# Wide operations in the setup, and the late loads issued by SyncE in the next stage

### What is the reference?

```python
def fp4_quant_dequant(x):
    """Blockwise FP4 (E2M1) quantize + dequantize along the last dim."""
    shape = x.shape
    xb = x.reshape(shape[:-1] + (shape[-1] // BLOCK, BLOCK))
    scale = jnp.max(jnp.abs(xb), axis=-1, keepdims=True) / 6.0
    scale = jnp.maximum(scale, jnp.float32(1e-12))
    xn = xb / scale
    idx = jnp.searchsorted(_MID, jnp.abs(xn))
    q = _GRID[idx] * jnp.sign(xn) * scale
    return q.reshape(shape)

def fp4_linear(x, w):
    xq = fp4_quant_dequant(x)
    wq = fp4_quant_dequant(w)
    return jnp.einsum('bsk,nk->bsn', xq, wq)
...
H, I = (128, 352)          # w_gate, w_up: (I, H); w_down: (H, I)
```

### What does the change do?

The gate and up weights become one tile of 128 by 768, quantised in one pass; the 32 rows of each that the third chunk lacks are filled by one more load each. Scale and gate of both layers and halves are made in one pass. The LATE loads, which both queues started in the setup, are started by SyncE alone, ahead of its first store of the attention inputs.

```diff
-        w4 = [load("s_w4g", [P, 3, P], None, own=lsb), load("s_w4u", [P, 3, P], None, own=lsb)]
+        w4 = load("s_w4gu", [P, 2, 3, P], None, own=lsb)
...
-                NOW.append((tile[0:m, c, :], src[a:a + m, :]))
+                NOW.append((w4[0:m, w, c, :], src[a:a + m, :]))
+            NOW.append((w4[m:P, w, c, :], src[0:P - m, :]))
...
+        k.late_loads = LATE
...
             sp.wait_ge(cleared, 1)
-            start(sp, 0, LATE, k.late)
...
-            act.wait_ge(cleared, 1)
-            start(act, 1, LATE, k.late)
             act.wait_ge(loaded, nload)
...
-            for c, (a, m) in enumerate(FCH):
-                for w in range(2):
-                    link(quantise(nc, link, w4[w][0:m, c, :], am[0:m, 0:8], sc[0:m, 0:8], rs[0:m, 0:8],
-                                  xn[0:m, 0:P], ex[0:m, 0:P], tt[0:m, 0:P]))
-            dve.sem_inc(quant_done, 2)
+            link(quantise(nc, link, w4[:].rearrange("p w c f -> p (w c f)"), am[:], sc[:], rs[:], xn[:], ex[:], tt[:]))
+            dve.sem_inc(quant_done, 1)
...
             for l in range(2):
-                link(nc.vector.tensor_copy(k.mod[:, l, :, :].rearrange("p a b -> p (a b)"), ps_mod[:, l, 0:6 * NB]))
-                for half in range(2):
-                    scale, gt = k.mod[:, l, 3 * half + 1, :], k.mod[:, l, 3 * half + 2, :]
-                    nc.vector.tensor_scalar(scale, scale, 1.0, None, ALU.add)
-
-                    link(nc.vector.tensor_scalar(gate[:], gt, 0.0, 2.0, ALU.is_ge, ALU.mult))
-                    link(nc.vector.tensor_scalar(gate[:], gate[:], 1.0, None, ALU.subtract))
-                    link(nc.vector.scalar_tensor_tensor(size[:], gt, -1.0, gt, ALU.mult, ALU.max))
-                    link(nc.vector.scalar_tensor_tensor(gt, size[:], 0.25, gate[:], ALU.max, ALU.mult))
+                last = nc.vector.tensor_copy(k.mod[:, l, :, :].rearrange("p a b -> p (a b)"), ps_mod[:, l, 0:6 * NB])
+            link(last)
+            scale, gt = (k.mod[:].rearrange("p l (h j) n -> p j (l h) n", j=3)[:, j, :, :] for j in (1, 2))
+            nc.vector.tensor_scalar(scale, scale, 1.0, None, ALU.add)
+
+            link(nc.vector.tensor_scalar(gate[:], gt, 0.0, 2.0, ALU.is_ge, ALU.mult))
+            link(nc.vector.tensor_scalar(gate[:], gate[:], 1.0, None, ALU.subtract))
+            link(nc.vector.scalar_tensor_tensor(size[:], gt, -1.0, gt, ALU.mult, ALU.max))
+            link(nc.vector.scalar_tensor_tensor(gt, size[:], 0.25, gate[:], ALU.max, ALU.mult))
...
             for s in range(2):
                 sp.sem_inc(stored[s], nstore)
+            for tile, src in k.late_loads:
+                sp.dma_start(tile, src).then_inc(k.late, 16)
             groups(sp, lambda: None, body)
```

More of the change, by code:

```diff
@@ L170, in setup @@
         convw_x = load("s_convw_x", [P, DCONV, DIN], d["convw_x"].partition_broadcast(P), when=NOW, own=lsb)
-        w4 = [load("s_w4g", [P, 3, P], None, own=lsb), load("s_w4u", [P, 3, P], None, own=lsb)]
+        w4 = load("s_w4gu", [P, 2, 3, P], None, own=lsb)
         w4d = load("s_w4d", [P, FI], d["w4d"], when=NOW, own=lsb)
-        for tile, src in zip(w4, (d["w4g"], d["w4u"])):
+        for w, src in enumerate((d["w4g"], d["w4u"])):
             for c, (a, m) in enumerate(FCH):
-                NOW.append((tile[0:m, c, :], src[a:a + m, :]))
+                NOW.append((w4[0:m, w, c, :], src[a:a + m, :]))
+            NOW.append((w4[m:P, w, c, :], src[0:P - m, :]))
         cT = [load(f"s_cT{l}", [P, NB], d[f"cT{l}"], when=NOW, own=lsb) for l in range(2)]
@@ L179, in setup @@
         ps_t = lctx.enter_context(nc.psum_tensor("ps_t", [P, 3, 512], F32))
-        am, sc, rs = (lsb(f"s_{n}", [P, 24]) for n in ("am", "sc", "rs"))
-        xn, ex, tt = (lsb(f"s_{n}", [P, 384]) for n in ("xn", "ex", "tt"))
+        am, sc, rs = (lsb(f"s_{n}", [P, 48]) for n in ("am", "sc", "rs"))
+        xn, ex, tt = (lsb(f"s_{n}", [P, 6 * P]) for n in ("xn", "ex", "tt"))
         silu_c = [lsb(f"s_silu_c{l}", [P, NB]) for l in range(2)]
-        gate, size = lsb("s_gate", [P, NB]), lsb("s_size", [P, NB])
+        gate, size = lsb("s_gate", [P, 4, NB]), lsb("s_size", [P, 4, NB])
         loaded, soon = sem("s_loaded"), sem("s_soon")
+        k.late_loads = LATE
         k.late, cleared = sem("s_late"), sem("selm_cleared")
@@ L233, in _ @@
             last.then_inc(mod_ready, 1)
+            pe.wait_ge(quant_done, 1)
             for w in range(2):
-                pe.wait_ge(quant_done, w + 1)
                 for c, (a, m) in enumerate(FCH):
-                    last = nc.tensor.transpose(ps_t[:, w, a:a + m], w4[w][0:m, c, :], k.ident[0:m, 0:m])
-            pe.wait_ge(quant_done, 3)
+                    last = nc.tensor.transpose(ps_t[:, w, a:a + m], w4[0:m, w, c, :], k.ident[0:m, 0:m])
+            pe.wait_ge(quant_done, 2)
             for c, (a, m) in enumerate(FCH):
```

### Where does the old version spend its time?

The page is one execution under the profiler, slowest core; times in us unless marked ns, Lnnn a source line. Parts: engine busy times, 40 slices in busy tenths (PEclk is TensorE's granted clock), DMA queues, the critical chain, the costliest instruction groups (busy, mean ns, idle before and its releaser), DMA issues. The chain is left out here.

```text
span 2190.3 us, 43092 instructions
## 1 busy us (share of the span) xinstructions
PE 1900.2 (87%) x13297; PEld 1335.7 (61%) x13297; DVE 1664.8 (76%) x3502; ACT 1267.4 (58%) x2398; POOL 806.0 (37%) x716
## 2 busy tenths in 40 slices
PE   3774999999859999999999997989998998587886
PEld 2442666666547777777777775666666665354543
DVE  5664888888758777877877865788788787388886
ACT  1442666666666676677667643555555555366663
POOL 0332444344435545555555551221221121055453
PEclk9997999999969999999999998999999999699998
DMA  6565322222100000000000000000000000000000
GB/s 220 159 177 145 88 86 83 84 83 85 49 1 1 1 1 0 0 0 0 0 0 0 0 1 1 0 0 0 0 0 0 0 0 0 1 10 17 17 14 20
DMA packets 108130, 73.50 MB, mean 34 GB/s; under 512 B 13432, under 2 KB 104784, under 8 KB 107440
## 3 DMA queue, kind: packets, MB, share of 16 engines
q1 hardware_dynamic: 104344, 66.63, 10.5%
q10 hardware_dynamic: 3736, 6.25, 0.8%
HBM read 45.57 MB, written 27.26 MB: 33 GB/s over the span
## 5 line engine op out<-in xcount | busy, mean ns | idle before, releaser
L1171 POOL TENSOR_TENSOR b_hidlow<-b_hid,b_hidhigh 128x512 fp32r<-128x512 f32 x272 | 350.9, 1290 | 335.7 <-ACT b_hidhigh L1214 335.7
L898 ACT ACTIVATE a_prob<-a_t 128x512 f32<-128x512 f32 x384 | 208.4, 595 | 117.5 <-PE a_t L780 117.5
L1234 ACT ACTIVATE b_act_g<-b_g 128x512 f32<-128x512 f32 x272 | 162.3, 597 | 167.3 <-PE b_c L1127 164.4
L937 DVE TENSOR_REDUCE a_negmax<-a_s 128x4 f32<-128x1024 f32 (+1 forms) x192 | 231.7, 1219 | 23.9 <-PE a_s L759 23.9
L1345 DVE TENSOR_TENSOR b_gu<-b_act_g,b_u 128x512 f32<-128x512 f32 x256 | 174.6, 682 | 91.5 <-ACT b_act_g L1234 91.5
L713 POOL TENSOR_SCALAR_AFFINE_SELECT a_prob<-a_prob 128x512 f32<-128x512 f32 (+1 forms) x192 | 150.3, 813 | 247.0 <-DVE a_mparts L945 244.2
L1214 ACT CAST b_hidhigh<-b_hid 128x512 fp32r<-128x512 f32 x272 | 167.7, 616 | 45.0 <-DVE b_hid L1354 44.0
L1354 DVE TENSOR_TENSOR b_hid<-b_gu,b_c 128x512 f32<-128x512 f32 x256 | 174.3, 681 | 4.2
L1703 POOL TENSOR_TENSOR c_adtu<-upto,c_adt 128x512 f32<-128x512 f32 x64 | 64.7, 1042 | 259.3 <-DVE c_adt L1782 259.3
L1138 PE MATMUL b_out<-b_hidhigh,b_wdhigh 128*128 128x512 f32 x272 | 154.1, 567 | 1.4 <-POOL b_hidlow L1171 1.4
L1538 PE MATMUL c_p<-wconv,c_hpad 128*128 128x256 f32 x512 | 121.8, 387 | 0.0
(11 more groups left out here) (340 smaller groups left out, 4925.2 us busy)
## 6 DMA issues: line engine op xcount, KB each, us to landing
parts_q<-a_partq SPq DMA_DIRECT2D x128, 128.0 KB, 2.3
a_qst<-parts_q SPq DMA_DIRECT2D x128, 128.0 KB
a_kst<-parts_k SPq DMA_DIRECT2D x256, 48.0 KB
parts_k<-a_partk SPq DMA_DIRECT2D x48, 128.0 KB, 2.4
a_kst<-parts_k SPq DMA_DIRECT2D x128, 32.0 KB
out<-xT SPq DMA_DIRECT2D x16, 256.0 KB, 2.0
xT<-in_xT ACTq DMA_DIRECT2D x1, 2048.0 KB, 13.3
xT<-in_xT SPq DMA_DIRECT2D x1, 2048.0 KB, 15.8
```

The source lines that it names most:

```text
L898: nc.scalar.activation(out, src, ACT.Exp, scale=float(HD) ** -0.5).then_inc(exp_done, 1)
L937: nc.vector.tensor_reduce(out, src, X, ALU.max, negate=True).then_inc(max_done, 1)
L1171: nc.gpsimd.tensor_tensor(hidp[1][:, slot, :], hid[:, (p + s) % 2, :], hidp[0][:, slot, :].bitcast(F32), ALU.subtract).then_inc(hlow_done, 1)
L1234: nc.scalar.activation(act_g[:, (p + s) % 2, :], ps_g[(p + s) % 2][:], ACT.Silu).then_inc(silu_done, 1)
```

### What were the times without the change?

| | |
|---|---|
| median of three runs | 2190.9 us |
| profiled execution | 2192.35 us, span 2190.3 us |
| busy share of the span: PE, DVE, ACT, POOL | 87%, 76%, 58%, 37% |
| setup: VectorE's wait for NOW ends, TensorE starts the next stage | 12.47 us, 40.53 us |
| both loads of xT: issued, time to landing | 10.47 and 10.58 us; 13.3 and 15.8 us |
| DMA rate of 20 to 30, 30 to 40, 40 to 50 us | 342, 277, 0 GB/s |
| SyncE's stores in the attention inputs: first, end of the last | 59.23 us, 187.4 us |

### What was predicted before the run?

VectorE was taken to bound the setup and SyncE's stores the attention inputs. The setup ending 10.5 us earlier, less 1 us lost on SyncE, gave 9.5 us: 2181.5 us expected, between 2177.5 and 2187, with 0.84 for faster.

### What happened to the run time?

Change in run time: -0.52%.

The changed kernel takes 2179.01 us (median of five runs, 2176.03 to 2180.05) against 2190.9 us: a ratio of 0.9948, 95% interval 0.9935 to 0.9961, which of 2190.9 us is 8.5 to 14.2 us less. Its profiled execution took 2176.03 us, span 2174.3 us.

What follows compares the result with a forecast made beforehand.

Steps and rivals of the forecast that it cites:

- VectorE alone sets the end of the setup: Setup before the change: VectorE works almost without a gap from 12.5 us to the end at 40.5 us; no transfer holds it.
- One wide quantisation costs 7 us instead of 15.6: Setup, VectorE: one wide quantisation, nine operations at about 7 us, replaces six narrow ones of 15.6 us, saving 8.6 us.
- One modulation round saves 2.4 us: Setup, scale and gate: one round over four times the width takes 2.3 us instead of four rounds, saving 2.4 us.
- Two more loads delay VectorE by 0.5 us: Setup start: two more loads ahead of the wait for the first loads add about 0.5 us.
- ScalarE, no longer held, delivers its activations in time: Setup: ScalarE, no longer held while issuing late loads, delivers its activations in time; setup ends near 30 us.
- The late loads end near 49.5 us and cost SyncE 1 us: Attention inputs, SyncE: 27 loads from 30 us, with one stall like 7.03 us, end near 49.5 us; loss put at 1 us.
- One queue might move the loads at only 120 GB/s: Late loads, 4.6 MB: SyncE held to about 68 us, first stores 19 us late, about 2199 us; no separate chance given.
- A late first store would be carried to the end: Attention inputs: SyncE has no slack to recover a late first store, due near 49 us; loss put at 1 us.

### Why the prediction held, and where it was off

The main cause of the measured gain is VectorE's shorter setup: the next stage starts at 29.70 instead of 40.53 us, 10.83 us earlier, and that lead was still 10.3 us at the last stage. For 4.2 us of it the late loads also had to leave their place ahead of ScalarE's activations: with the wide operations alone the stage started at 33.91 us and the kernel took 2185.04 us, with the move of the loads alone at 40.51 us and 2190.87 us.

- *VectorE alone sets the end of the setup.* Right for the kernel before and after. With narrow operations and only the loads moved, ScalarE's activations came 12 us earlier, and the stage still started at 40.51 us (40.53 before). It would not have stayed right with the wide operations alone: VectorE then waited 4.8 us for ScalarE and TensorE.
- *One wide quantisation costs 7 us instead of 15.6.* Measured 6.96 us instead of 15.59. Two durations at two widths were enough: 0.28 us for 128 columns and 0.52 us for 352 put a reduction over 768 at 0.96 us, and it took 0.94 us. The Trainium skill, VectorE: DVE Perf Modes, The TRN2 errata, says that a VectorE instruction on SBUF data pays a fixed cost and that small tiles pay it each, and gives (N+151)/0.96 ns for an fp32 addition of two tensors; for 768 columns that makes an estimate of 957 ns, and the trace agrees: 0.96 us for each of the three operations on two tensors.
- *One modulation round saves 2.4 us.* Mis-sized: it saved 2.71 us, 4.67 to 1.96 us.
- *Two more loads delay VectorE by 0.5 us.* Measured 0.50 us (12.47 to 12.97 us), but the closeness is partly luck: with the same two loads VectorE started at 12.55 us with the wide operations alone, and at 12.83 us where ScalarE's late loads stood behind its activations. The setup's end was forecast 10.5 us earlier and came 10.83 us earlier.
- *ScalarE, no longer held, delivers its activations in time.* Right, and it was worth 4.2 us of the stage's start, which the prediction did not put a number to. With the late loads left in the setup but issued after ScalarE's activations the start was 29.56 us and the time 2179.24 us, the same as with the move. What counted was the order of ScalarE's instructions, not the stage in which the loads start.
- *The late loads end near 49.5 us and cost SyncE 1 us.* This step failed. They ended at 46.55 us, with a stall of 3.81 us where 7 had been allowed, 2.4 us before the first store at 48.93 us, which therefore did not wait for them. The stage's first store did come 0.53 us later after its start than before (19.23 against 18.70 us), but that is not the loads: with the wide operations and the loads back in the setup it came 19.51 us after the start. The first rotation product of the stage (two matmuls of 512 columns) took 1.47 us before, and 2.02 to 2.08 us with the change, with the wide operations alone and with the move alone; in the second group it took 1.12 us before and after. So TensorE reached the speed of the second group about half a microsecond later, counted from the stage's start. The granted clock of that stretch is 1.00, full speed by the profile, before and after, and the cause stays open.
- *One queue might move the loads at only 120 GB/s.* It moved 416 GB/s between 41.0 and 46.5 us. The Trainium skill, DMA: Bandwidth & Descriptors, Issuing engines are not separate DMA queues, says that issuing from several engines saves only issue time, since all transfers run on the same sixteen DMA engines; this agrees with the traces: with the wide operations alone, where both queues issued the late loads, it was 413 GB/s between 30 and 35 us.
- *A late first store would be carried to the end.* Mostly right: with 24 more loads ahead of it, it was 11.0 us late, the last store 9.05 us and the kernel 10.25 us (2189.26 us). The prediction gave SyncE no slack; it made up about 2 us up to the last store.

The forecast of 2181.5 us is 2.5 us above the median. About 0.8 us of that is in the lead, 10.3 us at the last stage where 9.5 us were forecast: 0.3 us come from the setup, most of it the modulation, and 0.5 us from the attention inputs, which lost 0.46 us of the lead (10.83 to 10.37 us at the last store) and not 1 us. That some of it was lost at all is luck for the forecast, as the late loads did not cause it. The rest, some 1.7 us, lies within the scatter of the last stage, whose length was 284.3 to 290.0 us in six profiled executions, and can't be given to the change.

### What carries over to other kernels?

Before a chain on one engine is shortened, look at when the other inputs of its later steps are ready: here 4.2 of the 10.8 us would have been lost to a wait that the slow chain had hidden. An engine that computes should issue loads that nobody waits for behind its own urgent work, since one stalled issue holds every instruction after it. And the slot for such loads on another queue is good only up to the moment when that queue has its first urgent transfer: here 2.4 us were left.

### What was not expected of the hardware?

With the wide operations alone, issuing a late load stalled for 7.24 us on ScalarE's queue and 7.37 us on SyncE's, each with a 2 MB load of the input and other loads queued ahead, for a load of 128 KB and one of 4 KB; most issues of the setup take about 0.45 us. In all three kernels whose late loads were issued in the setup it was, on each queue, the eleventh load behind the input's that stalled; the stalls began between 14.66 and 17.27 us and ended between 21.96 and 22.63 us. In the changed kernel, with all the late loads on one queue behind no such input, the longest stall was 3.81 us. Where the late loads were issued did not show in the next stage either: from its start to the end of its last store it took 146.8 us before, 147.3 us with the change, and 147.6 to 147.8 us with the wide operations alone, the move alone, and the late loads behind ScalarE's activations.
